# A metaformer's Sinkhorn stage: residual, bias and convolution summed by TensorE instead of VectorE

### What is the reference?

```python
def sinkhorn_knopp(H_tilde, t_max=20):
    M = jnp.exp(H_tilde)
    for _ in range(t_max):
        M = M / jnp.sum(M, axis=-1, keepdims=True)
        M = M / jnp.sum(M, axis=-2, keepdims=True)
    return M
...
H_pre = jax.nn.sigmoid(alpha_pre * coeffs[:, :n])
H_post = 2.0 * jax.nn.sigmoid(alpha_post * coeffs[:, n:2 * n])
H_res = sinkhorn_knopp(alpha_res * coeffs[:, 2 * n:].reshape(B, n, n))
h_in = jnp.einsum('bn,bnchw->bchw', H_pre, x_l)
h_out = conv3x3(h_in, conv_w) + conv_b
post_part = jnp.einsum('bn,bchw->bnchw', H_post, h_out)
res_part = jnp.einsum('bnn,bnchw->bnchw', H_res, x_l)
return jnp.mean(res_part + post_part, axis=1)
...
x = x + _L2_conv_ref(_ln_c(x), ...)
```

### What does the change do?

The eight additions between the steps go. ScalarE scales the convolution's two banks into `base`. TensorE sums the residual, the bias (broadcast over tiles) and the scaled convolution into banks 4 and 5, by fp32 matmuls with the identity. The last operation of the stage is split in two halves that read these banks.

```diff
@@ ScalarE, after the last stack_in
+            for h in range(2):
+                act.wait_ge(S["bias_scaled"], 1)
+                act.wait_ge(S["conv_out"], h + 1)
+                nc.scalar.activation(base[:, 8 * h:8 * h + 8, :], bank[h][:, :].rearrange("p (t c) -> p t c", c=C), ACT.Copy,
+                                     scale=sc[:, 5:6]).then_inc(S["conv_scaled"], 1)
             split("ln5")
@@ VectorE, between the chain's steps
                 elif step == 5:
-                    V.tensor_scalar_mul(cbs[:, :], K["convb"], sc[:, 3:4])
-                elif step in (6, 7, 8, 9):
-                    add_bias(step - 6)
+                    V.tensor_scalar_mul(cbs[:, :], K["convb"], sc[:, 3:4]).then_inc(S["bias_scaled"], 1)
...
-                elif step in (20, 22, 26, 28):
-                    add_conv((20, 22, 26, 28).index(step))
@@ VectorE, after the chain
-            seq(V.scalar_tensor_tensor(res[:, :, :], xn[:, :, :], sc[:, 4:5], base[:, :, :], ALU.mult, ALU.add))
+            dve.wait_ge(S["base_out"], 1)
+            for h in range(2):
+                t = slice(8 * h, 8 * h + 8)
+                last = V.scalar_tensor_tensor(res[:, t, :], xn[:, t, :], sc[:, 4:5],
+                                              bank[4 + h][:, :].rearrange("p (t c) -> p t c", c=C), ALU.mult, ALU.add)
+            seq(last)
             ln(5, res, EPS_T)
@@ TensorE, after the last conv_tile
+            def base_parts(rows, first=False, last=False):
+
+                for h in range(2):
+                    mm = T.matmul(bank[4 + h][:, :], ident, rows(h), start=first, stop=last, skip_group_check=True)
+                return mm
+
+            base_parts(lambda h: res[:, 8 * h:8 * h + 8, :], first=True)
+            pe.wait_ge(S["bias_scaled"], 1)
+            base_parts(lambda h: cbs[:, :].unsqueeze(1).broadcast_to([P, 8, 64]))
+            pe.wait_ge(S["conv_scaled"], 2)
+            base_parts(lambda h: base[:, 8 * h:8 * h + 8, :], last=True).then_inc(S["base_out"], 1)
             warm_for_norm(5, 18)
```

More of the change, by code:

```diff
@@ L236, in metaformer @@
             "cent_ready fsq_ready proj_out "
-            "pads_set stack_T stack_act pool_out phis_ready phis_copied poolT_in co_out cz_ready "
+            "bias_scaled conv_scaled base_out pads_set stack_T stack_act pool_out phis_ready phis_copied poolT_in co_out cz_ready "
             "ce_ready conv_out cb_sq norm_out norm_set z_squared zz_ready dot_out nd_ready max_ready idx_ready gathered0 gathered1 gathered2 gathered3 stored").split()}
@@ L1310, in _ @@
             V.tensor_tensor(co[:, :], co[:, :], K["alpha"], ALU.mult).then_inc(S["cz_ready"], 1)
[L1312 to L1324, removed]
             dve.wait_ge(S["ce_ready"], 2)
```

### What did one profiled run look like?

The page is one execution under the profiler, slowest core; times in us unless marked ns, Lnnn a source line. Parts: engine busy times, 40 slices in busy tenths (PEclk is TensorE's granted clock), DMA queues, the critical chain, the costliest instruction groups (busy, mean ns, idle before and its releaser), DMA issues.

```text
span 441.4 us, 8975 instructions
## 1 busy us (share of the span) xinstructions
PE 352.5 (80%) x3344; PEld 198.2 (45%) x3344; DVE 377.2 (85%) x1294; ACT 212.0 (48%) x394; POOL 118.7 (27%) x125
## 2 busy tenths in 40 slices
PE   7879988869987477999999988402789597189995
PEld 3347443435775332666666655300344231044553
DVE  4987788899997688799999997888876978788997
ACT  2483455223103224888887864200355343039994
POOL 4000020100000001888888870000000017404543
PEclk9998999989999688999999999855899885589999
DMA  8900000000000000000000000000000001000000
GB/s 327 403 7 1 0 3 0 4 1 1 0 0 1 1 0 1 1 3 4 1 1 3 2 2 1 1 0 1 1 1 0 1 4 28 19 1 1 14 15 24
DMA packets 2938, 9.73 MB, mean 22 GB/s; under 512 B 592, under 2 KB 1232, under 8 KB 2768
## 3 DMA queue, kind: packets, MB, share of 16 engines
q1 hardware_dynamic: 1376, 5.23, 3.0%
q10 hardware_dynamic: 1008, 3.42, 1.9%
q0 software_dynamic: 512, 0.53, 0.6%
HBM read 8.63 MB, written 0.52 MB: 21 GB/s over the span
## 4 chain that ended last, share of the span: by engine, by line
PE 32%; DVE 20%; issue 4%; ACT 2%; POOL 2%; DMA 1%; DVEq 0%; ACTq 0%
PE bank L1517 8%; PE bank L1486 8%; PE bank L1487 7%; DVE both L956 3%; POOL kvx_mem L386 2%; DVE hx L1357 2%; DVE rs L1331 2%; DVE rs L1355 1%; PE bank L1422 1%; PE bank L1872 1%; PE bank L1870 1%; PE bank L1543 1%; DVE bst L669 1%; PE bank L1507 1%; DVE xn L692 1%
## 5 line engine op out<-in xcount | busy, mean ns | idle before, releaser
L358 POOL TENSOR_TENSOR kvx_mem<-kvx_mem 128x512 f16<-128x512 f32 x64 | 74.3, 1163 | 100.0 <-ACT kvx_mem L493 100.0
L1422 PE MATMUL bank<-xs 128*128 128x512 f16 x185 | 51.6, 439 | 43.9 <-DVE bst L669 42.5
L1517 PE MATMUL bank<-w_high,kvx_mem 128*128 128x64 f16 x768 | 58.0, 193 | 2.4 <-POOL kvx_mem L358 1.8
L1517 PE MATMUL bank<-w_low,kvx_mem 128*128 128x64 f16 x768 | 57.7, 193 | 0.0
L1517 PEld LDWEIGHTS bank<-w_high,kvx_mem 128*128 128x128 f16 x768 | 50.4, 98 | 13.8 <-POOL kvx_mem L358 2.2
L1422 PEld LDWEIGHTS bank<-xs 128*128 128x128 f16 x185 | 19.7, 110 | 71.7 <-DVE bst L669 43.5
L1517 PEld LDWEIGHTS bank<-w_low,kvx_mem 128*128 128x128 f16 x768 | 48.6, 98 | 7.0
L1486 PE MATMUL bank<-xs,w_high 128*128 128x512 f16 x128 | 49.1, 383 | 3.3 <-DVE kvx_mem L1010 2.7
L1487 PE MATMUL bank<-xs,w_low 128*128 128x512 f16 x128 | 49.0, 383 | 0.0
L1010 DVE SCALAR_TENSOR_TENSOR kvx_mem<-kvx_mem,bank 128x512 f32<-128x512 f32 x64 | 43.6, 682 | 4.9 <-ACT kvx_mem L488 3.8
L488 ACT ACTIVATE kvx_mem<-bank 128x512 f32<-128x512 f32 x64 | 38.0, 596 | 19.1 <-PE bank L1487 19.0
(11 more groups left out here) (353 smaller groups left out, 739.7 us busy)
## 6 DMA issues: line engine op xcount, KB each, us to landing
kvx_mem<-in_m SPq DMA_DIRECT2D x1, 2560.0 KB, 13.7
pack_l<-in_l ACTq DMA_DIRECT2D x1, 898.5 KB, 19.1
kvx_mem<-in_m SPq DMA_DIRECT2D x1, 768.0 KB, 18.9
pack_c<-in_c ACTq DMA_DIRECT2D x1, 648.0 KB, 5.7
pack_l<-in_l SPq DMA_DIRECT2D x1, 586.5 KB, 15.4
pack_x<-in_x SPq DMA_DIRECT2D x1, 512.0 KB, 5.5
pack_half<-in_half ACTq DMA_DIRECT2D x1, 512.0 KB, 7.7
pack_c<-in_c ACTq DMA_DIRECT2D x1, 512.0 KB, 14.0
```

Source lines behind the costliest of these rows:

```text
L358: nc.gpsimd.tensor_tensor(gl[:, n % DEPTH, :], gw[:, n % DEPTH, :], gh[:, n % DEPTH, :], ALU.subtract).then_inc(S["unit_low_pool"], 1)
L1422: T.matmul(bank[unused][:, :], xs[:, 0:P], xs[:, 0:512], start=True, stop=True)
L1517: mm = T.matmul(out_bank[:, at + 64 * t:at + 64 * t + 64], part[:, n % DEPTH, P * t:P * t + P], w[f"w2_{m}"][:, 64 * un:64 * un + 64], sta ...
```

### What were the times without the change?

| what | value |
|---|---|
| time, median of 3 runs | 443.35 us (442.99 to 444.17) |
| span of the profiled execution | 441.4 us |
| VectorE busy over the span | 377.2 us (85%) |
| TensorE busy over the span | 352.5 us (80%) |
| ScalarE busy over the span | 212.0 us (48%) |
| Sinkhorn chain on VectorE, first to last reduction's start | 276.92 to 304.63 us |
| last convolution matmul ends | 280.8 us |
| next TensorE work, the warming matmuls | 306.43 us |
| bias additions (L1315), 128x256, each | 412 to 414 ns, x4 |
| convolution additions (L1321), 128x256, each | 475 to 476 ns, x4 |
| fp32 128x512 identity matmuls elsewhere (L1644), each | 592 to 1031 ns |

### What did the forecast say?

The prediction took VectorE's Sinkhorn chain alone to set the pace where the change acts. It summed 443.35 - 1.8 (additions) + 0.1 (halves and semaphore wait) = 441.65 us, and predicted 441.6 us, between 440.7 and 442.8.

### Did it help?

Run time stayed within half a per cent, down by 0.38%.

The changed kernel takes 442.35 us, the median of 20 runs (440.73 to 445.62), against 443.86 us for the kernel before, also of 20 runs (442.94 to 446.03). The ratio of the two is 0.9962 with a 95% interval of 0.9948 to 0.9976: 0.4% faster. That ratio is worth 1.7 us; the medians themselves lie 1.5 us apart.

A forecast was written before the change was run, and what follows sets the result against it.

The forecast's parts named there:

- The additions cost 1.8 us of the chain, half of their busy time: VectorE's Sinkhorn chain: four additions at 0.19 us and four at 0.25 save 1.8 us, against 3.6 us busy time.
- The last operation, in two halves from PSUM, costs 0.1 us more: Stage end on VectorE: two halves take 1.3 us against 1.285 for one; 0.1 us allowed, including the new semaphore wait.
- TensorE and ScalarE do the moved work unseen: Beside the chain: scalings of about 0.6 us each and 6.2 us of matmuls finish before 290 us, 13 us early.
- What follows moves with the chain, and nothing gives the gain back: Normalisation, warming matmuls, transposes and third MoE hang on the chain and move with it, keeping the whole gain.
- a late rise of the clock: TensorE's warming matmuls, 312 to 320 us: at half rate, end up to 447.2 us; slower by over 0.3% given 0.06.

### Why was the prediction right, and where it was not?

The main cause is the shorter chain of dependent small operations on VectorE. Taking the eight additions out of it and adding nothing made the kernel 1.8 us faster (441.78 against 443.55 us); the whole change with the additions put back into the chain was no faster than the kernel before (443.81 us). The forecast was 441.6 us with a range of 440.7 to 442.8; 442.35 us was measured.

- *The additions cost 1.8 us of the chain, half of their busy time.* Right. From the chain's first reduction to the operation that ends it the traces show 27.90 us before, 27.93 with the additions put back, and 26.03 to 26.05 in all five traces without them: 1.85 to 1.90 us. The price was read from the distance of neighbouring reductions (0.64 us in a step of reduction, reciprocal and multiplication alone, 0.83 and 0.89 in one with an addition placed into it); from the additions' own durations it would have come out as 3.55 us, twice too much. Trainium skill, page "VectorE: DVE Perf Modes", section "The DRAIN you can't avoid": an operation behind another starts once the pipeline is empty, but one that isn't held starts earlier. The trace agrees with the exception: the addition starts 0.09 us behind a reduction that is recorded for 0.17 us. Two other operations that stay between the steps, 0.40 us each on a single partition (1x256), still make their steps 0.84 us long in the changed kernel (284.00 to 284.84 and 285.47 to 286.31 us); so 0.4 us of the same price is still in the chain.

- *The last operation, in two halves from PSUM, costs 0.1 us more.* Right: it puts 1.44 us in front of the normalisation, and the single one put 1.32.

- *TensorE and ScalarE do the moved work unseen.* Right in effect, with a size too large: 6.2 us were allowed for TensorE's six matmuls, and they took 5.4 (280.67 to 286.04 us), ending 17 us before their result is read; ScalarE's two scalings took 1.27 us, where 1.2 were allowed. The duration of the slowest record of such a matmul had been taken for the price of one; in a row, at a granted clock of 1.00, six took 5.37 us, 0.9 us each. Trainium skill, page "FP8 and Floating Point Precision", section "TensorE Precision Notes": a true fp32 matmul makes four passes through the array. From the start of one fp16 matmul of 512 columns to the next the trace before the change has 0.214 us at a clock of 1.00 (317.50 to 319.00 us for seven), and four times that is an estimated 0.86 us; the trace of the change agrees, as its third pair of fp32 matmuls starts 1.72 us behind the second (282.44 to 284.16 us). With these six matmuls alone put into the kernel without the additions, it took 441.20 us, against 441.78 without them (0.9962 and 0.9957 of the kernel before in their own comparisons): no price is seen.

- *What follows moves with the chain, and nothing gives the gain back.* Held by the medians, missed by the profiled execution, whose span stayed at 441.4 us. In the two traces with the short chain in which TensorE's clock kept its higher level behind the normalisation, the spans were 438.7 and 439.5 us. In the profiled execution of the changed kernel TensorE's clock fell to its lower level behind the normalisation's transposes (0.67 against 1.00) and the stretch from there to the transposes of the third MoE's gates took 10.21 us instead of 8.84. The forecast had a late rise of the clock as the way to a slower end; instead the clock rose earlier during the 18 warming matmuls, which only keep TensorE busy while VectorE normalises (0.80 against 0.69 over the normalisation), and fell behind them. The sum's matmuls alone didn't bring it about in the one trace of them: without the additions and without the rest of the change, the stretch took 8.83 us at 1.00. Nor does it need a long idle time in front of the transposes: with 24 warming matmuls for 18 and 0.65 us of idle time the clock was 0.81 again. What makes it fall there is not settled. All four traces with ScalarE's scaling and the halves from PSUM beside the sum show it (0.67, 0.81, 0.81, 0.81), the three others none. The seven also differ in when the clock rose: 4.8 to 5.0 us behind the first warming matmul in the three that kept the higher level, 4.0 to 4.2 us in the three at 0.81, 3.0 us in the one at 0.67. In these executions the fall goes with an early rise, and whether the change or the single execution makes the rise early is open. The price can be bounded: the kernel with all of the change except the shorter chain was at 1.0006 of before (0.9985 to 1.0027), so the rest of the change costs at most 1.2 us by that interval.

The distance between 441.6 forecast and 442.35 us measured is mostly the starting point: the sum began at 443.35 us, the median of three runs, where 20 runs gave 443.86. From its own start the kernel gained 1.5 us by the medians and 1.7 us by the ratio, where 1.7 us was forecast.

### What carries over to other kernels?

In a chain of dependent small operations, a filler (an independent operation placed into the wait between two of them) costs what it adds to the distance between two steps, not its own duration: read it from neighbouring steps with and without one before deciding what to move away. Work moved to an engine that idled beside this chain showed no price in the medians, as its result was ready 17 us before the end of a chain of 26. A gain of 0.4% is below the spread of one execution, so judge it by the length of the changed stretch in every trace and by many runs, not by the span of one profile.

### What did the runs show of the hardware that was not expected?

The changed kernel's executions differ by up to 4.9 us, and the mean granted clock of TensorE roughly goes with it: of 20 executions of the changed kernel the fastest took 440.73 us at a mean clock of 0.911, the slowest 445.62 us at 0.896; in later runs of it, of it with 24 warming matmuls, and of the kernel with the additions left out and only TensorE's matmuls put in, all six executions at a mean clock of 0.901 took 444.19 to 444.65 us, whatever the kernel, 1.8 to 3.3 us above the medians. The falls lie in different places: in one trace of the changed kernel behind the transposes (1.37 us), in another ahead of the Sinkhorn chain (1.66 us more of waiting by VectorE). Trainium skill, page "TensorE: Matmul & The Clock Gate", section "Part 1: The HAM clock gate (the "warmup" mystery)": the moment at which the clock changes differs between runs of one kernel. The traces agree: the same 18 warming matmuls took 5.53 us in one execution of the changed kernel and 6.05 in another.
